# First attention: three PSUM banks for the ring of projections and transposes, one for the scores

### Which function is being tuned?

```python
def _L0_xattn_ref(x, context, mask, W_q, W_k, W_v, W_o, b_o):
    q = (x @ W_q).reshape(b, n, HEADS, DIM_HEAD)
    k = (context @ W_k).reshape(b, j, HEADS, DIM_HEAD)
    v = (context @ W_v).reshape(b, j, HEADS, DIM_HEAD)
    sim = jnp.einsum('bihd,bjhd->bhij', q, k) * scale
    sim = jnp.where(mask[:, None, None, :], sim, max_neg)
    attn = jax.nn.softmax(sim, axis=-1)
    out = jnp.einsum('bhij,bjhd->bihd', attn, v).reshape(b, n, INNER)
    return out @ W_o + b_o

x = x + _L0_xattn_ref(_layernorm(x, axis=-1), ctx_768, mask_BxS2_bk0, ...)
x = x + _L0_ffn_ref(_layernorm(x, axis=-1), ...)
...
```

### What was edited?

The ring has three banks in place of two, and the scores have one in place of two. TensorE waits, before use n of the ring, for evacuation n - 2 in place of n - 1 (that is, a use waits for the one three before it to be copied out, where it was two before it). The scores of tile n wait for the scores of tile n - 1 to be taken, where it was n - 2. The order of the work on every engine stays.

```diff
-        ring = [m.ps(f"ring{i}") for i in range(2)]
-        sp_ = [m.ps(f"s{i}") for i in range(2)]
+        ring = [m.ps(f"ring{i}") for i in range(3)]
+        sp_ = m.ps("s")
...
-                slot = ring[n % 2]
+                slot = ring[n % 3]
...
-                wait(pe, ring_evac, n - 1)
+                wait(pe, ring_evac, n - 2)
...
-                wait(pe, s_taken, n - 1)
+                wait(pe, s_taken, n)
...
-                            last = pe.matmul(sp_[t % 2][r, c0:c0 + SEQ], qt[r, u, p, tok], kt[r, u, p, tok],
+                            last = pe.matmul(sp_[r, c0:c0 + SEQ], qt[r, u, p, tok], kt[r, u, p, tok],
...
-                src = sp_[t % 2][:, :].rearrange("p (a b s) -> p a b s", b=2, s=SEQ)
+                src = sp_[:, :].rearrange("p (a b s) -> p a b s", b=2, s=SEQ)
```

### What does the profiler show before the change?

The page is one execution under the profiler, slowest core; times in us unless marked ns, Lnnn a source line. Parts: engine busy times, 40 slices in busy tenths (PEclk is TensorE's granted clock), DMA queues, the critical chain, the costliest instruction groups (busy, mean ns, idle before and its releaser), DMA issues. The chain is left out here.

```text
span 1583.2 us, 28105 instructions
## 1 busy us (share of the span) xinstructions
PE 1182.9 (75%) x8831; PEld 774.7 (49%) x8831; DVE 1112.0 (70%) x5293; ACT 816.7 (52%) x1675; POOL 446.8 (28%) x625
## 2 busy tenths in 40 slices
PE   1878999999985576647494777778777737599974
PEld 0456666666655232212392554545545527466653
DVE  2487666666679467989755999999999950266535
ACT  1455555555542238857553555454555524377751
POOL 0022232323222000000005444443434320167760
PEclk9999999999997798879797676675666757699997
DMA  7000000000000800000000000000000304011100
GB/s 195 17 21 13 14 25 13 25 13 25 14 14 1 106 0 0 0 0 0 1 0 10 11 17 16 11 21 11 20 12 18 80 11 82 24 39 46 47 28 11
DMA packets 69977, 40.09 MB, mean 25 GB/s; under 512 B 38666, under 2 KB 62676, under 8 KB 69844
## 3 DMA queue, kind: packets, MB, share of 16 engines
q1 hardware_dynamic: 68276, 35.32, 9.9%
q10 hardware_dynamic: 1568, 3.18, 0.6%
HBM read 26.73 MB, written 11.76 MB: 24 GB/s over the span
## 5 line engine op out<-in xcount | busy, mean ns | idle before, releaser
L1672 DVE MATCH_REPLACE8 at_rest<-at_m,at_rest 128x64 f32<-128x64 f32 x768 | 150.4, 208 | 0.0
L833 DVE TENSOR_TENSOR at_sd<-at_s,at_mk 128x512 f32<-128x512 f32 x64 | 44.1, 690 | 135.3 <-PE at_s L683 135.0
L782 POOL TENSOR_TENSOR at_pr<-at_sd,at_sm 128x512 f32<-128x512 f32 x64 | 67.0, 1047 | 190.5 <-DVE at_sm L844 190.5
L1384 PE MATMUL at_ring<-at_ht,g_m 128*96 128x512 f32 x128 | 106.8, 985 | 11.1 <-ACT at_ht L1456 11.1
L1670 DVE MAX8 at_m<-at_rest 128x8 f32<-128x64 f32 x768 | 106.2, 210 | 0.9
L1433 PE MATMUL at_f<-g_film,at_ut 97*128 97x256 f32 x128 | 63.5, 648 | 47.1 <-ACT at_ut L1495 47.1
L1398 PEld LDWEIGHTS at_s<-at_ctxt,at_qm 98*128 98x128 f32 x512 | 76.1, 230 | 33.0 <-issue 27.5
L1564 POOL TENSOR_TENSOR at_df<-at_so,at_rest 128x512 f32<-128x512 f32 x32 | 40.5, 1265 | 182.8 <-ACT at_rest L1477 182.8
L751 ACT COPY at_pts<-at_pt 128x512 f32<-128x512 f32 x64 | 37.5, 586 | 104.1 <-PE at_pt L691 104.1
L1039 PE MATMUL gate_p<-ffn_h_t,g_up_t 128*128 (+1 forms) x96 | 59.0, 765 | 36.0 <-DVE ffn_peak L1091 30.7
L1398 PE MATMUL at_s<-at_ctxt,at_qm 98*128 98x64 f32 x512 | 75.5, 311 | 12.3 <-ACT at_ctxt L1458 11.4
(11 more groups left out here) (309 smaller groups left out, 3186.1 us busy)
## 6 DMA issues: line engine op xcount, KB each, us to landing
at_ctxn<-in_ctx SPq DMA_DIRECT2D x32, 192.0 KB, 2.6
at_mk<-mask_rows SPq DMA_DIRECT2D x16, 256.0 KB, 3.6
skewed_taps<-g_taps_sb SPq DMA_DIRECT2D x1, 4096.0 KB, 32.5
mix_tb<-skewed_taps SPq DMA_DIRECT2D x16, 256.0 KB, 4.7
out<-g_x SPq DMA_DIRECT2D x16, 256.0 KB, 2.5
u_t<-at_ut ACTq DMA_DIRECT2D x16, 194.0 KB
mx_ut<-u_t SPq DMA_DIRECT2D x16, 194.0 KB
g_x<-in_x SPq DMA_DIRECT2D x2, 512.0 KB, 6.0
```

The costliest lines, as they stand in the source:

```text
L782: pool.tensor_tensor(pr[:, t % 2, :, :], sd[:, n % DEEP, :, :], sm[:, n % DEEP, :].unsqueeze(2).to_broadcast([P, 8, SEQ]), ALU.mult).then_ ...
L1384: last = pe.matmul(slot[0:C, :], g.m1[:, k - 1, :], ht[:, x.u, :], start=True, stop=True)
L1672: last = dve.match_replace(rest[:, x.par, k, :], m8[:, x.par, k, r, :], src[:, x.par, k, :], -3.0e38)
```

### How long did it take before?

| | |
|---|---|
| time, median of 3 runs (lowest to highest) | 1587.65 us (1585.13 to 1589.8) |
| the profiled execution: time, span | 1584.99 us, 1583.2 us |
| mean granted TensorE clock of the span | 0.83 |
| busy over the span: PE, DVE, ACT, POOL | 1182.9, 1112.0, 816.7, 446.8 us |
| scores matmuls (L683), first to last start | 55.9 to 492.0 us |
| PE idle before the turn (L691), on POOL | 67.1 us, 46 times |
| DVE idle before it takes the scores (L833), on PE | 135.0 us, 55 times |

### What was predicted before the run?

It took TensorE to bound the first attention: 0.18 + 0.18 + 0.4 = 0.76 us per quad, times 13.3 quads, gives 10 us, plus perhaps 1 us for the first and last quads; forecast 1577 us, range 1569 to 1584.

### Faster or slower?

The edit saved 0.98% of the run time.

The change takes 1571.18 us (median of 4 runs, 1570.67 to 1572.03), against 1586.39 us for the kernel before: a ratio of 0.9902, 95% interval 0.9883 to 0.992, or 15 us less. In a second comparison, on another occasion, it was 1571.56 against 1588.62 us, a ratio of 0.9901 (0.988 to 0.9923). The profiled execution has a span of 1570.2 us, where before it was 1583.2.

The account below looks back on a forecast made before the run.

Parts of the forecast that it names:

- TensorE bounds the stretch, so its waits for the ring count: First attention, about 110 to 462 us: TensorE busy 132.03 of 135 us; removed waits give 0.76 us per quad, 10 us.
- The late load: Batches of keys, queries and values: load due at 264.68 comes at 265.18, mostly hidden, counted as 0.18 us per batch.
- The transposes of the fourth tile: Context transposes in a quad's fourth tile: they wait 0.33 us for ScalarE; 0.4 us gain counted with loads going ahead.
- The values gain nothing: Values tile: its turn already waits 0.26 us for GpSimd, so the values' 0.18 us only lengthens that wait.
- One bank for the scores costs nothing: Scores: VectorE, idle for 3.42 us, takes them at once in 0.69 us; the next follow some 6 us later.
- The first and last quads give perhaps 1 us: First and last quads of the first attention, where VectorE has more to do: perhaps 1 us gained.
- The loss of clock: Gapless TensorE loses full clock: a tenth less over 100 us gives 1597 us or so; slower overall had chance 0.04.

### Why was the prediction right, and which term was too small?

**The main cause.** TensorE fills a bank of the ring with a projection or a set of transposes (a use), and ScalarE copies it out. TensorE no longer waits for ScalarE to have copied out the use two before. With the banks of the change but that wait put back, the kernel took 1589.91 us, 1.0006 of before (0.9992 to 1.0019); without it 1571.18 us, 0.9902 of before (0.9883 to 0.992). The predicted 1577 us, in 1569 to 1584, holds the measured time, and the forecast of faster is what came. The gain was 15 us, and 17 us in a second comparison, where some 11 were predicted. The term that was too small is that of the first quads (a quad is four tiles of 128 tokens).

**Where the gain lies.** The times of the starts of four matmuls cut the first attention into stretches: the first scores, the turns (transposes of the probabilities) of the 9th and of the 57th tile, twelve quads apart, and the last turn. Each row is the profiled execution of one kernel, in us:

| kernel | first scores at | to the 9th tile's turn | twelve quads | to the last turn |
|---|---|---|---|---|
| before | 55.91 | 79.50 | 318.65 | 54.33 |
| banks of the change, old wait everywhere | 58.40 | 80.37 | 318.69 | 55.65 |
| old wait for keys and queries | 56.99 | 81.42 | 312.90 | 54.10 |
| old wait for keys and queries of the first three quads | 56.40 | 77.98 | 308.64 | 54.15 |
| old wait for the transposes | 57.44 | 75.74 | 314.55 | 54.26 |
| old wait for the first three values | 55.02 | 75.90 | 308.72 | 53.65 |
| the change | 56.98 | 75.58 | 308.68 | 54.20 |
| the change, second profile | 54.67 | 75.80 | 308.65 | 53.57 |

Between the profiles before and after, the twelve quads give 10.0 us and the stretch ahead of them 3.9 us. The end gives 0.1 us, and 1.1 us are lost before the first scores, where the two profiles of the change itself differ by 2.3 us. That makes the 13.0 us between the spans.

**TensorE bounds the stretch, so its waits for the ring count: right.** A quad went from 26.55 to 25.72 us, by 0.83 us, where 0.76 was predicted. It was counted 13.3 times, for 10 us. Quads of this length stand only 12 times in the trace, for 10.0 us, so that the product came out right is in part luck. Over 155 to 430 us, these lines give the stretch before and then after (bounds; us, busy PE, PEld, DVE, ACT, POOL; clock, DMA share, GB/s):

```profile
155.00:430.00 275.00, 269.05 (x3531) 176.47 (x3530) 176.40 (x500) 157.81 (x320) 79.01 (x91) 1.00 0.07 19
```

```profile
155.00:430.00 275.00, 270.18 (x3615) 184.20 (x3614) 182.10 (x528) 161.83 (x330) 83.55 (x97) 1.00 0.08 20
```

Busy time says almost nothing of the change (269.05 and 270.18 us), while the counts show it: every engine does 2 to 7% more instructions in the same time. (The length of a quad says 3.2%; the bounds cut the quads in different places.) Ends of matmuls are modelled and overlap the waits behind them. The wait had to be read from the starts of the weight loads (in a batch of keys 0.93 us apart at the third projection, 0.43 with the change) and not from the idle time of TensorE.

The Trainium skill says in Perfetto Trace Analysis, in the section Matmuls, that independent groups of matmuls should rotate through different PSUM banks, so that the evacuation of one overlaps the matmuls of the next. The traces agree: a rotation through two banks left waits of 0.83 us in a quad of 26.55 us, and a third bank took them away.

**The parts of a quad.** The late load costs 0.17 us in a batch of keys or queries (3.87 to 3.70 us), where 0.18 was predicted: most of the delay hides under passes that still run, as the prediction had it. The transposes of the fourth tile gave 0.49 us, where 0.4 was predicted. Putting the old wait back for the transposes alone made the quad 26.21 us and the kernel 1579.28 us. Putting it back for keys and queries alone made the quad 26.08 us. In the table, the first costs 5.9 us and the second 4.2 us of the twelve quads, together the whole 10 us.

**The values gain nothing: right.** The tile with the values has another chain: scores, VectorE, GpSimd, turn. TensorE came 0.17 us earlier and waited 0.18 us longer for GpSimd (0.44 for 0.26 us). With the old wait for the first three values alone the kernel took 1570.7 us, 0.9891 of before (0.9871 to 0.9912), no slower than the change.

**One bank for the scores costs nothing: right as a whole.** The banks of the change with the old wait stayed at the time of before. There is one exception in the trace, at the very start, where two tiles' scores stand one behind the other: the second waits 0.9 us for VectorE, once:

```profile
59.02 1.15 PE L683 MATMUL at_s<-at_kt,at_qt 64*64 64x64 f32 x32 [0.88 <-DVE at_sd L833]
```

It costs nothing there: in the keys behind it TensorE waits for ScalarE anyway, whose first copy of keys starts 5.95 us after the first scores before and 5.96 us with the change. From then on, VectorE has taken the scores some 4 to 5 us before the next are due.

**The first and last quads give perhaps 1 us: wrong for the first, they give several.** This is the term that was too small. It was argued that where VectorE has more to do, TensorE's waits count less. That overlooked that ScalarE is late there too. Before the loop's first keys can be copied, ScalarE has to do the exponentials of two tiles, and each of these waits for VectorE. The kernel before shows it in one line, TensorE idle for 2.57 us in the middle of a batch of keys:

```profile
62.48 3.78 PE L635 MATMUL at_ring<-at_ctxt,s_wk 96*128 96x512 f32 x4 [2.57 <-ACT at_kt L665]
```

The change shows 0.62 us at this place. Not all of the difference is gained: with one bank for the scores, the keys start 3.11 us after the first scores and not 2.01, and with that bank but the old wait the idle time is 1.48 us. At the full clock, this batch of keys up to the scores takes 5.37 us with the old wait for keys and queries and 4.51 us with the change: 0.86 us for one batch, where a later one costs 0.17 us.

With the old wait put back for the keys and queries of the first three quads only, the kernel took 1577.97 us against 1571.56 us: 6.4 us for six batches, where 0.17 us each would be 1 us. The table shows where it can lie. To the 9th tile's turn, the four profiles with the short wait for keys and queries take 75.6 to 75.9 us, and the four with the long one 78.0 to 81.4 us.

How the start's gain is made up is only in part shown. The two profiles of that last pair differ by 4.1 us and not by 6.4: 2.2 us up to the 9th tile's turn, and most of the rest (1.7 us) before the first scores. Two of the six batches stand there, but the change alone varies by 2.3 us there. So of the 6.4 us, 2.2 are seen, 0.86 of them in the first keys of the loop, and some 4 stay open. The clock may have a part in them. Between the first scores and the first turn, the granted clock is 0.75, 0.90, 1.00 and 0.87 in the four profiles with the long wait, and 1.00 in all four with the short one. Up to the 9th tile's turn, the profile with the long wait and the highest mean clock (0.93) takes 78.0 us, the others (0.89 to 0.91) 79.5 to 81.4. But the stretches at the half level (1.2 GHz) move from run to run in the first 130 us, and with the short wait it is 75.6 us at 0.93 and 75.9 at 0.96. So this is a likeness and no proof; no run here holds the clock fixed.

**The loss of clock didn't come.** The strongest way to a slower time was a TensorE without gaps that loses its full clock. Over 155 to 430 us the granted clock is 1.00 before and after.

### What carries over to other kernels?

Where one engine fills banks of PSUM and another empties them, compare the time from the start of a fill until its bank is copied out with the time of the fills that fit in between: here the copy of the first fill ended 0.4 us after the load for the third could have started, and one more bank was enough. Take the bank from a buffer whose reader waits for its writer all the time. Then sum the steady period and the start apart: at the start the copying engine stood behind other work here, and the third bank was worth 0.86 us in the loop's first batch of keys, where it was worth 0.17 us in a later one.

### What did the runs show of the hardware?

A weight load that came 0.50 us late cost only 0.17 us of a batch of projections (3.87 for 3.70 us). The loads stand one pass of 0.43 us ahead of the matmuls that use them, and the pass that ran covered the rest. For four transposes of 128 columns in one use the cost was larger than the profile's idle time: a record of 0.33 us was worth 0.49 us, as the modelled end of the matmuls ahead (0.60 us after their start) covers part of the wait, and the next ones can start 0.44 us after them.
